# Two-layer transformer on 8 cores: x of the first tile turned between two low-rank folds, new orders of the work, padded keys of the second tile partly by VectorE and ScalarE, last sums by token tile

## The diff under test

- Orders: all four strings are new. x of tile 0 is turned between the first and the second foldw instead of behind the second.
- Padded keys of tile 1: for the heads j = 0 and 1 of each block, VectorE (j = 0) and ScalarE (j = 1) write whole 128-row blocks as the turned keys times a column that is 1 on the head's own rows and 0 elsewhere (`own_rows`, summed from the identity matrix, piece rows1). The DMA copies and the DMA zeros for these two heads of tile 1 are gone. Tile 0 stays as it was, and so do the heads 2 and 3.
- Gated blocks of tile 0 get 8 buffers in `w2_0` in place of 4 in `stage`.
- Last sums and stores go by token half; in the last unit of a tile the matmuls are ordered by token half, and for tile 1 the two halves lie in different PSUM banks (7 and 1).

```diff
--- before
+++ after
 TENSOR_ORDER = (
-    "foldw*2 xT0 foldw roped*2 foldw roped*2 values foldo roped scores foldo roped scores foldo roped scores xT0 "
...
-    "exp1*2 qkv1*2 again1 exp1*2 out1 exp1 fill1 exp1*2 out1 exp1*2 fill1*2 exp1 out1 exp1 max1 exp1 max1 fill1 "
-    "max1 out1 max1*2 token1 max1 again1 max1 exp1 max1 attn1 exp1 max1 exp1 again1 max1 exp1 project1 exp1 "
-    "max1*2 exp1 out1 max1 exp1 again1 exp1 max1*2 turn4 exp1*2 max1 out1 logits1 exp1 again1 exp1 up1 exp1 out1 "
-    "exp1*3 up1 out1 up1 token1 cw1 up1 attn1 up1 project1 up1*2 down1 up1*2 turn4 up1*2 logits1 up1 down1 up1 "
-    "down1 up1 down1*2 up1*2 down1 up1*2 down1 up1*3 cw1 up1*6 down1 up1*5 down1*5 up1*2 down1*5")
+    "foldw xT0 foldw*2 roped*2 foldw roped*2 foldo*2 values roped scores roped scores foldo*2 roped scores xT0 "
...
+    "turn3 exp1*2 max1 qkv1*2 again1 exp1*2 out1 exp1*2 fill1*2 exp1*2 out1 exp1 max1 exp1 out1 exp1 max1 fill1 "
+    "exp1 fill1 max1*2 out1 max1 again1 token1 max1 exp1*2 max1*2 exp1 attn1 max1 exp1 again1 max1 project1 max1 "
+    "exp1 out1 max1 exp1 max1 exp1*2 max1 again1 max1 turn4 out1 exp1 max1 exp1 logits1 exp1 again1 exp1 up1 "
+    "exp1*2 up1 exp1*2 out1 up1 out1 token1 up1 cw1 attn1 up1 project1 up1*4 turn4 up1*2 logits1 up1*2 down1 up1 "
+    "down1 up1 down1*2 up1*3 down1*2 up1*2 down1 up1 cw1 up1*10 down1*3 up1*2 down1 up1 down1*7")
 SCALAR_ORDER = (
-    "highw*2 ropek highw high highw high values high foldo exps*2 scale exps scale*2 exps foldo scale exps*2 "
...
-    "scale*2 pair exps*3 pair scale langs0 scale exps scale*2 pair experts0 up0*2 pair up0*6 langs0 up0*4 "
-    "experts0 up0*13 fill1*2 up0*3 fill1*2 again1 up0*4 exp1 again1 exp1*3 again1 exp1*2 again1 exp1*3 out1 fill1 "
-    "exp1*2 out1 exp1 fill1 exp1*2 out1 fill1 exp1*2 fill1 out1 again1 exp1*3 again1 exp1*3 out1 exp1 again1 "
-    "exp1*3 out1 exp1 gate1 again1 exp1*2 out1 exp1*3 up1 out1 up1*11 gate1 up1*22")
+    "highw ropek highw*2 high*2 highw high values foldo exps*2 scale exps*2 scale exps scale*2 exps foldo scale "
...
+    "scale pair exps scale exps*2 scale pair exps scale langs0 scale pair scale experts0 up0 pair up0*7 langs0 "
+    "up0*4 experts0 up0*11 fill1*2 up0*3 fill1*2 up0*4 again1 up0*2 exp1*2 again1 exp1*3 again1 exp1 again1 "
+    "exp1*2 out1 exp1*2 fill1 exp1 fill1 exp1 out1 exp1 alone1 out1 exp1*3 fill1*2 out1 again1 alone1 exp1*3 "
+    "again1 exp1 out1 exp1*4 again1 exp1*3 gate1 again1 exp1 out1 exp1*4 out1 up1 out1 up1*11 gate1 up1*22")
 VECTOR_ORDER = (
-    "side0*3 sumw side0*3 sumw*2 spin sum spin sumw spin sum spin low side1 low sum side1 spin side1 low max*2 "
-    "spin max inv side1 spin inv max side1 inv side1 probT max spin inv max probT spin max inv probT spin max inv "
...
-    "up1 side1 up1*2 side1 up1 side1*3 up1 side1*3 weigh1*2 up1*3 side1*5 weigh1 side1 weigh1 side1 up1 side1*3 "
-    "up1 side1 weigh1 side1*4 up1 side1 weigh1 side1 up1 side1 up1 side1 up1 side1*3 up1*2 side1 up1*4 weigh1*2 "
-    "up1*6 weigh1*2 end1 weigh1 up1 weigh1 up1 weigh1*2 up1*2 weigh1*2 end1")
+    "side0*4 rows1 sumw side0 sumw side0 sumw spin*2 sumw sum spin sum spin low side1 low side1 sum spin side1 "
+    "low max*2 spin max inv side1 spin max side1*2 inv max inv max spin inv probT inv probT spin probT max spin "
...
+    "side1 up1*2 side1*3 up1 side1 up1*2 side1 up1 side1*3 up1*2 side1 up1 side1*2 weigh1*2 up1 side1*6 weigh1 "
+    "side1 up1 side1*2 up1 side1 up1 side1*2 weigh1 side1*2 weigh1 side1*2 up1 side1 up1 side1 weigh1 side1 up1 "
+    "side1*3 up1*2 side1 up1 weigh1 up1*7 weigh1 up1 end1 up1 weigh1*2 up1*2 weigh1*2 up1*2 weigh1*4 end1")
 POOL_ORDER = (
-    "root0 loww*3 sum high loww root1 low load0 sum high sum low sum high*2 scale low*2 foldo sum*2 high low "
...
-    "scale high root0 low1 low scale low1*5 pads1 clear1 scale low1 root1 padv1 root0 rows1*2 padv1 pads1 clear1 "
-    "root1 rows1*2 root0 root1")
+    "root0 loww*3 sum high loww root1 low load0 sum high low sum*2 high*2 scale low*2 foldo sum high sum low "
...
+    "low1*2 low low1*2 high low root0 scale low1*2 scale low1 clear1 root1 pads1 padv1 pads1 low1 root0 rows1*2 "
+    "clear1 padv1 root1 rows1*2 root0 root1")
@@ -255,6 +255,7 @@
 
 
         k_more = sb("k_more", [P, G1 * S], F32R)
+        own_rows = sb("own_rows", [P, HPG])
         alone_area = [[wqkv0[:, :], k_more[:, :]], [w1_0l[:, :]]]
         alone_parts = [part.rearrange("p (j g s) -> p j g s", g=G1, s=S) for parts in alone_area for part in parts]
@@ -275,10 +276,8 @@
 
         UP1_BANK = [4, 5, 6]
         silu1 = k_area[:, 0:len(UP1_BANK) * S].rearrange("p (q s) -> p q s", s=S)
-        NG1 = 4
-        gated = stage[:, :, :].rearrange("p n c -> p (n c)")[:, 0:2 * NG1 * S]\
-            .rearrange("p (x j s) -> p x j s", x=NG1, j=2)
-        gated_B = probs[:, :].rearrange("p (x j s) -> p x j s", x=UNITS - 1, j=2)
+        gated = [area.rearrange("p (x j s) -> p x j s", x=UNITS - 1, j=2)
+                 for area in (w2_0[:, :, :].rearrange("p c d -> p (c d)"), probs[:, :])]
         h1T = h_area[:, :].rearrange("p (x j s) -> p x j s", x=4, j=2)
         WIDE = 4
         wide_area = [[wqkv0[:, q * WIDE * S:(q + 1) * WIDE * S] for q in range(3)] + [k_more[:, :]],
@@ -296,7 +295,7 @@
         wo0_loaded, w2_0_loaded, w2_1_loaded = signal("wo0_loaded"), signal("w2_0_loaded"), signal("w2_1_loaded")
         w1h_loaded, w1qkv_loaded, w13h_loaded = signal("w1h_loaded"), signal("w1qkv_loaded"), signal("w13h_loaded")
         stage_loaded = [signal(f"stage_loaded{n}") for n in range(2)]
-        y_stored = signal("y_stored")
+        y_stored, tile_done = signal("y_stored"), signal("tile_done")
         rows_stored = [signal(f"rows_stored{s}") for s in range(NS)]
         wide_loaded = [[signal(f"wide_loaded{s}{q}") for q in range(4)] for s in range(NS)]
@@ -330,6 +329,7 @@
         qkv1_psum, qkv1_ready, stacked1, turned1, turned1_out = map(signal, (
             "qkv1_psum", "qkv1_ready", "stacked1", "turned1", "turned1_out"))
         alone_zeroed = [signal(f"alone_zeroed{s}") for s in range(NS)]
+        rows_known, alone_first, alone_second = map(signal, ("rows_known", "alone_first", "alone_second"))
         alone_more = [[signal(f"alone_more{s}{n}") for n in range(G1 // 2)] for s in range(NS)]
         alone_ready = [[signal(f"alone_ready{s}{n}") for n in range(G1 // 2)] for s in range(NS)]
         scores1_psum, max1_ready, again_psum, again_ready, scoresT_psum, exp1_ready, group_psum, o1_ready = map(
@@ -446,6 +446,10 @@
 
             s, h = divmod(u, NH1)
             return s, h, h // HPG, h % HPG
+
+        def down_out(s, t):
+
+            return (bank[3] if s == 0 else bank[7] if t == 0 else bank[1])[:, t * D:(t + 1) * D]
 
         def unit(x):
@@ -508,10 +512,9 @@
                         sp.dma_start(w2_0[:, :, :], a["w2_0"]).then_inc(w2_0_loaded, 16)
                 sp.wait_ge(added0, NS)
                 sp.dma_start(w2_1[:, :, :], a["w2_1"]).then_inc(w2_1_loaded, 16)
-                for s in range(NS):
+                for s in range(1):
                     sp.wait_ge(alone_zeroed[s], 16 * len(alone_area[s]))
                     for n in range(G1 // 2):
-
                         sp.wait_ge(turned1_out, 4 * s + 2 * n + 1)
                         for j in range(HPG // 2):
                             rows, g = slice(PAD1 * j, PAD1 * (j + 1)), slice(2 * n, 2 * n + 2)
@@ -528,9 +531,10 @@
                                          cw_rows[s][h, WIDE * q:WIDE * (q + 1), :].partition_broadcast(64))\
                                 .then_inc(wide_loaded[s][q], 16)
                 for s in range(NS):
-                    sp.wait_ge(y_ready, s + 1)
-                    sp.dma_start(out[:, s], xres[:, s]).then_inc(y_stored, 16)
-                sp.wait_ge(y_stored, 16 * NS)
+                    for t in range(T):
+                        sp.wait_ge(y_ready, T * s + t + 1)
+                        sp.dma_start(out[:, s, t], xres[:, s, t]).then_inc(y_stored, 16)
+                sp.wait_ge(y_stored, 16 * NS * T)
 
             @block.tensor
             def _(pe):
@@ -777,7 +781,10 @@
                 def scores1(u):
                     s, h, g, j = h1_of(u)
                     k = k_alone(s, j)
-                    pe.wait_ge((alone_ready if j < HPG // 2 else alone_more)[s][g // 2], 16 * HPG // 2)
+                    if s and j < HPG // 2:
+                        pe.wait_ge(alone_second if j else alone_first, g // 2 + 1)
+                    else:
+                        pe.wait_ge((alone_ready if j < HPG // 2 else alone_more)[s][g // 2], 16 * HPG // 2)
                     pe.wait_ge(turned1_out, 4 * s + (2 if g < 2 else 4))
                     if u == 1:
@@ -910,15 +920,19 @@
                         pe.wait_ge(hid1_ready, weighed_before(x) + 1)
                     if x == 0:
                         pe.wait_ge(w2_1_loaded, 16)
-                    for j, c in enumerate(chunks):
-                        for t in range(T):
```

(99 more changed lines are left out.)

## What the kernel has to compute

```python
x = x + L0_attn(layernorm(x))  # 16 query, 4 key/value heads of 64; W + low-rank B A folded in; rope; softmax; Wo
x = x + L0_ffn(layernorm(x))   # 8 experts of 512 (gelu), router, the 2 best weighed
x = x + L1_attn(layernorm(x))  # 16 heads of 8
x = x + L1_ffn(layernorm(x))   # 32 experts of 64, silu(x w1) * (x w3), gates, the 4 best, w2; one shared expert of 128

def L1_attn(x):
    q, k, v = split(x @ W_qkv + b_qkv)             # each (tokens, 16 heads, 8)
    energy = einsum('bqhe,bkhe->bqhk', q, k)
    attn = softmax(energy) / sqrt(128)
    return einsum('bihv,bvhd->bihd', attn, v).reshape(B, N, 128) @ W_out + b_out

def L1_ffn(x):
    cw = zeros(T, 32) with the 4 gate weights of each token
    y = sum over e of cw[:, e] * ((silu(x @ w1[e] + b1[e]) * (x @ w3[e] + b3[e])) @ w2[e] + b2[e])
    z = silu(x @ sw1 + sb1) * (x @ sw3 + sb3) @ sw2 + sb2
    return y + z
```

## Baseline

| | |
|---|---|
| time, median of 3 runs | 231.24 us (231.18 to 231.29) |
| time of the profiled execution | 231.52 us |
| its span on the slowest core | 229.5 us (all cores 228.0 to 229.5 us) |
| TensorE matmul busy | 219.6 us, 96% of the span |
| VectorE busy | 172.8 us, 75% |
| ScalarE busy | 146.5 us, 64% |
| GpSimd busy | 78.4 us, 34% |
| DMA | 24.84 MB |
| granted TensorE clock | 0.999 to 1.000 on all cores |

### Profiler output for the unedited kernel

One profiled execution on the slowest core, in us unless ns is written; L12 is line 12 of the kernel. 1 busy time (PEld: TensorE's weight loads), 2 busy tenths in 40 slices (PEclk: granted clock), 3 DMA queues, 4 the chain that ended last, 5 costly groups with the idle time before them and its releaser, 6 DMA issues.

```text
span 229.5 us, 5481 instructions; the slowest of 8 cores (228.0 to 229.5 us)
## 1 busy us (share of the span) xinstructions
PE 219.6 (96%) x1878; PEld 195.0 (85%) x1878; DVE 172.8 (75%) x527; ACT 146.5 (64%) x378; POOL 78.4 (34%) x130
## 2 busy tenths in 40 slices
PE   8799999999999989999999999899999898999995
PEld 6688878778887779999999999876787588999995
DVE  4879998998979844664678157991798998998772
ACT  2548999999879971589533646558577835545410
POOL 5659999999968702000010140001110001000000
PEclk9999999999999999999999999999999999999999
DMA  5899970020348697011530120731100009501950
GB/s 114 247 94 302 347 285 0 3 91 0 97 146 275 202 197 168 1 26 74 156 139 0 40 54 0 246 124 49 46 0 4 0 10 232 136 0 43 234 121 23
DMA packets 7272, 24.84 MB, mean 108 GB/s; under 512 B 1813, under 2 KB 3246, under 8 KB 6478
## 3 DMA queue, kind: packets, MB, share of 16 engines
q1 hardware_dynamic: 5950, 15.16, 25.3%
q0 software_dynamic: 1120, 9.24, 13.4%
q10 hardware_dynamic: 176, 0.09, 0.2%
HBM read 23.12 MB, written 0.33 MB: 102 GB/s over the span
## 4 chain that ended last, share of the span: by engine, by line
PE 79%; DVE 13%; DMA 3%; issue 2%; SPq 1%; ACT 1%; DVEq 0%
PE bank L726 13%; PE bank L543 10%; PE bank L538 9%; PE bank L540 8%; PE bank L539 8%; PE bank L916 7%; PE bank L670 7%; PE bank L634 5%; PE bank L788 3%; PE bank L682 3%; DMA probs<-in_lora_w 3%; PE bank L817 2%; PE bank L831 2%; DVE rope_area L1375 1%; DVE probs L1402 1%
## 5 line engine op out<-in xcount | busy, mean ns | idle before, releaser
L1096 ACT ACTIVATE h_area<-bank,b 128x256 f32<-128x256 f32 x64 | 25.8, 474 | 22.1 <-PE bank L540 14.7
L726 PE MATMUL bank<-w,h_area 128*128 128x128 f32 x256 | 32.5, 276 | 0.0
L1055 ACT ACTIVATE probs<-bank,nmax 128x256 f32<-128x256 f32 x64 | 29.4, 471 | 3.3 <-DVE nmax L1426 1.8
L726 PEld LDWEIGHTS bank<-w,h_area 128*128 128x128 f32 x256 | 30.6, 192 | 0.2
L1134 ACT ACTIVATE k_area<-bank,b 128x256 f32<-128x256 f32 x34 | 16.0, 474 | 21.5 <-PE bank L540 21.4
L1184 POOL TENSOR_TENSOR rstd<-var,minus_half 128x2 f32<-128x2 f32 x8 | 5.6, 704 | 69.3 <-DVE var L1344 69.3
L538 PE MATMUL bank<-xT_l,w_h 128*128 128x256 f32 x88 | 26.2, 297 | 0.0
L1062 ACT ACTIVATE probs<-probs,rsums 128x256 f32<-128x256 f32 x56 | 24.8, 507 | 0.7 <-DVE rsums L1437 0.6
L540 PE MATMUL bank<-xT_h,w_h 128*128 128x256 f32 x88 | 24.8, 282 | 0.0
L1113 ACT ACTIVATE probs<-bank 128x512 f32<-128x512 f32 x32 | 18.3, 599 | 7.0 <-PE bank L817 6.3
L1426 DVE TENSOR_REDUCE nmax<-bank 128x2 f32<-128x512 f32 x32 | 21.2, 681 | 0.6 <-PE bank L634 0.4
(11 more groups left out here) (221 smaller groups left out, 572.2 us busy)
## 6 DMA issues: line engine op xcount, KB each, us to landing
w_h<-in_w POOLq DMA_DIRECT2D x1, 2176.0 KB, 11.5
stage<-in_w SPq DMA_DIRECT2D x4, 544.0 KB, 5.0
stage<-in_w SPq DMA_DIRECT2D x4, 512.0 KB, 7.1
w<-in_w SPq DMA_DIRECT2D x1, 2048.0 KB, 20.0
w_0h<-in_w POOLq DMA_DIRECT2D x1, 2048.0 KB, 13.9
w_0l<-in_zeros POOLq DMA_DIRECT2D x1, 2048.0 KB, 10.6
w_0l<-cw_rows SPq DMA_DIRECT2D x8, 256.0 KB, 5.8
wqkv<-in_zeros POOLq DMA_DIRECT2D x1, 1536.0 KB, 10.0
```

Of the source, the lines that this page charges most:

```text
L726: mm = pe.matmul(bank[4 + ee % 2][:, t * D:(t + 1) * D], hT[:, (ee % 2) * 4 + c, t * P:(t + 1) * P], w2_0[:, 4 * (ee % E0) + c, :], start= ...
L1055: act.activation(prob[:, i % 4, t, :], s_bank(i)[:, t * S:(t + 1) * S], ACT.Exp, bias=nmax[:, i % 4, t:t + 1], accum_out=psums[:, i % 4, t ...
L1096: act.activation(hT[:, c % 8, :], bank[n % 2][:, c % 2 * S:(c % 2 + 1) * S], ACT.Gelu, bias=b1_0[:, c % C0:c % C0 + 1]).then_inc(hid0_read ...
```

## On the chip

Run time stayed within half a per cent, down by 0.23%.

The time fell from 231.4 to 230.92 us (medians of 20 runs each); the ratio is 0.9977, with a 95% interval of 0.9968 to 0.9986. That is 0.53 us, slightly over 0.2%. The ratio leaves out one execution of each kernel (258.29 and 256.89 us) in which some cores ran at a lower granted clock.

A forecast was written before the change was run, and what follows sets the result against it. TensorE was taken as the bound, busy 219.6 of 229.5 us, so only its idle time could shrink: 231.24 - 0.5 (middle) - 0.1 (end), start 0, gives about 230.7 us, 8 times in 10 between 229.6 and 231.9.

The forecast's parts named there:

- the middle: TensorE's waits inside the kernel: new orders and the deeper gated buffer should win back a part, -0.5 us.
- the end: Behind the last matmul: last sum by token tile perhaps 0.28 us instead of 0.42, store half as large; counted -0.1 us.
- the start: Ahead of the first matmuls and early waits: the longest wait, 1.4 us, ends with a transfer not issued earlier; counted 0.
- about a quarter of the inner waits: Share of some 6 us of TensorE waits inside the kernel that new orders and deeper gated buffer win back: -0.5 us.
- the first store's issue of 0.35 us: At the end: this issue stands ahead of the second half's store in the queue; the end counted as -0.1 us.
- its risk: 168 to 192 us, VectorE nearly full: delayed maxima or second turn starve TensorE 0.5 to 1 us, about 232.0; slower 0.23.
- the earlier turn of x: At the start: turning x earlier moves a stall of VectorE, not TensorE's longest wait of 1.4 us; counted 0.
- the wait of 1.4 us for the low-rank transfer: At the start: TensorE's longest wait, ended by a transfer of low-rank factors that the change does not issue earlier; counted 0.
- The padded keys: Tile 1: no listed TensorE wait is for their copies, so making half on VectorE and ScalarE removes none.
- the 0.6 us that were estimated: Padded keys of tile 1: two added passes over 128x512 on each of VectorE and ScalarE, 0.6 us apiece.

## Looking back

### Why the prediction was right, and what its parts were worth

The prediction was 230.7 us, 0.54 us under before, of which 0.5 us by fuller use of TensorE in the middle and 0.1 us at the end. Measured: 0.53 us (ratio 0.9977, 0.9968 to 0.9986). The sum and the direction held; the split did not. By TensorE's idle time the start, counted as 0, cost 0.4 us, the middle gave the 0.5 us, and the end gave 0.3 in place of 0.1 us, 0.45 us in all. That the total came so near is luck: the loss that was not foreseen at the start and the gain that was sized too small at the end stand against each other, and the "about a quarter of the inner waits" that gave 0.5 us rested on no row.

**Main cause.** The gain has two parts. The larger is the end: from the start of the last add to the end of the span the kernel took 2.67 us before and 2.33 us after (medians of the eight cores). The smaller is inner idle time of TensorE, +0.38 - 0.24 - 0.18 + 0.35 - 0.43 = -0.12 us net from the start to 216 us. Both were taken apart on the chip. With only the last sums by token half added to the old kernel, the same stretch at the end fell to 2.40 us, with nothing moved from 24 to 216 us, ratio 0.9993 (0.9982 to 1.0003). With only these sums put back in the new kernel it rose to 2.66 us and the ratio was 0.9991 (0.9979 to 1.0003), so the rest of the change is worth about 0.2 us by time and 0.1 us by idle time, and the last sums the other 0.3 us (0.9977 / 0.9991 = 0.9986). By the time of the slowest core neither part is resolved, as each interval reaches past 1. The span averaged over all cores and executions resolves the first: 228.36 against 228.69 us with the last sums alone. It does not resolve the second: 228.70 against 228.79 us with everything but them. So the end is shown as the main cause, while a net gain of the rest is what the traces suggest, and the times do not show it.

**The end, predicted -0.1 us, was the mis-sized term.** The shorter add was right: 0.29 us on 128x128 in place of 0.42 on 128x256, 0.13 us. The error was to expect that the first store's issue of 0.35 us would hold up the second. The first add starts 0.45 us ahead of the second (225.89 and 226.34 us), so its store is issued from 226.21 us on (two issues take 0.81 us in all) and the queue is free by the time the second sum is done, at 226.63 us. What then follows is shorter too: from the end of the last add to the end of the span 2.24 us before (227.26 to 229.5) and 2.07 us after (226.63 to 228.7), with half the bytes in the last store. The two are 0.13 + 0.17 = 0.30 us on the slowest core of each (0.34 us by the medians of the cores). The Trainium skill (DMA: Bandwidth & Descriptors, Anatomy of one DMA, there for transfers issued by GpSimd) puts about 2.0 us of a transfer down as fixed, whatever its size. The trace agrees for this store of SyncE, in that halving the bytes took only 0.17 of 2.24 us away.

**The middle, predicted -0.5 us, came to -0.24 - 0.18 + 0.35 - 0.43 = -0.50 us of idle time from 24 us on.** The waits for a weighed block (0.6 us) and for exponentials (0.5 us) went, and the idle time from 24 to 96, 144 to 168 and 192 to 216 us fell by 0.24 + 0.18 + 0.43 = 0.85 us. Whether the weighed block came in time by the deeper buffer or by the order was not tested apart. The new order gave back 0.35 us from 168 to 192 us, the very stretch of the wait for exponentials, where a transpose now waits 0.66 us for ScalarE's copy and another 0.26 us wait has come. The prediction had named this place as its risk, with 0.5 to 1 us from the new passes or the new order; it came in smaller, and it is the order: with the passes alone in the old kernel this stretch idled 0.68 us as before, and with the passes taken out of the new kernel it still idled 1.03 us. The wait of 0.9 us for the maxima did not move at all.

**The start, predicted 0, cost 0.38 us of idle time.** For the earlier turn of x the step held: turning x between the folds in the old kernel, with nothing else changed, gave a ratio of 1.0009 (0.9996 to 1.0021). What the prediction left out is the rest of the new order there. It does a part of the output fold earlier, which used to fill TensorE's time while VectorE splits the turned x of tile 1, and so this wait grew from 0.22 to 0.63 us. It did so on all eight cores of every traced kernel with the new start, and with the old start it was 0.22 us in every one. Also, the wait of 1.4 us for the low-rank transfer that the prediction put there as an obstacle has this length on one core only: three others of the same execution show 1.0, 0.7 and 0.3 us, and four none. It is the scatter of a transfer, not a bound of the kernel. A better start was not made: with the old one put in front of the new rest the 0.41 us came back, but a wait of 0.51 us at the seam had come in with it, and the ratio was 0.9998 (0.9984 to 1.0013).

**The padded keys, predicted as free of effect, are where the reasoning was too narrow.** That no listed wait of TensorE was for the DMA copies of padded keys was true of the old trace, and the inference was that replacing them wins nothing. In the old order this is what happened, and worse: with the passes alone the kernel was slower, 1.0024 (1.0013 to 1.0035), with TensorE idle 2.15 in place of 1.71 us from 144 to 168 us. But the new order needs them. The old one had the first scores of tile 1 at 160.4 us (median of the cores), and copies that were issued from 156.94 us on (slowest core, where these scores came at 160.85 us) and took some 2.1 us to land were there in time. The new one has these scores at 157.7 us, 0.9 us after the end of the VectorE pass that makes their keys:

```profile
156.36 0.49 DVE L1762 TENSOR_SCALAR w_0l<-w_0h,own_rows 128x512 fp32r<-128x512 f32 x1 [1.17 <-ACT w_0h L1097]
...
157.74 0.40 PE L795 MATMUL bank<-w_0l,w_0h 128*128 128x256 f32 x2
```

With the copies put back into the new order TensorE waited 1.2 us for them on four cores and 2.6 to 2.9 us on the others. On the latter the clock fell to half for a while, and the kernel took 236.16 us, ratio 1.0193 (1.0169 to 1.0218). So of the two halves, new passes and new order, the passes alone lost and the order without them lost more; together, without the last sums, they gave 0.9991, an interval that reaches past 1. The passes cost 0.48 us on VectorE and 0.74 us on ScalarE each, near the 0.6 us that were estimated.

### What to carry to other kernels

A wait that a trace doesn't show can still be what forbids an order: before calling a transfer free, ask how early its reader could run if it weren't there. Judge new orders by idle time per stretch over all cores, as gains of 0.2 to 0.4 us in one stretch are given back in the next, and a wait seen on the slowest core alone may be scatter. Before moving a piece of work forward, look at what wait it covers where it stands: the output fold taken from behind the turn of x of tile 1 laid 0.4 us bare. At the very end, splitting the last sum and its store pays if the first half's sum and issue fit ahead of the second half's result.

### What the runs showed of the hardware

A wait of 2.6 to 2.9 us inside a kernel that otherwise ran at 2.4 GHz took TensorE to 1.2 GHz on four of eight cores. Their spans were 234.2 to 234.6 us, against 229.2 to 230.0 us on the four cores that waited 1.2 us. So some 1.4 to 1.7 us more of waiting cost 5 us. The copies that TensorE waited for were the same 64 KB on all cores; they took 2.8 us or more to land on the four slow cores and 2.0 to 2.1 us on the others. Which cores fell changed from one execution to the next.
